# Banded and roped attention: a ring of five stacked units, split parts in two buffers, projections and stacking one step ahead, weights loaded stage by stage

**Profile.** The page is one execution under the profiler, slowest core; times in us unless marked ns, Lnnn a source line. Parts: engine busy times, 40 slices in busy tenths (PEclk is TensorE's granted clock), DMA queues, the critical chain, the costliest instruction groups (busy, mean ns, idle before and its releaser), DMA issues. The chain is left out here.

```text
span 1607.5 us, 28520 instructions
## 1 busy us (share of the span) xinstructions
PE 1297.7 (81%) x9212; PEld 1058.4 (66%) x9212; DVE 1032.0 (64%) x2837; ACT 795.2 (49%) x1946; POOL 591.6 (37%) x973
## 2 busy tenths in 40 slices
PE   1788978899499999999564788864916899779998
PEld 1677755799378888887343566643914777658887
DVE  3666745346487777778586678853335676478776
ACT  1244544110487777777351444542301454457886
POOL 5355650000254444444334010126055666632222
PEclk9998979799699999999786889986956999789999
DMA  6432300000730000000005323201113333022120
GB/s 209 54 47 44 41 2 1 1 1 1 244 98 5 4 5 4 1 2 1 0 1 136 47 46 46 41 11 42 35 35 50 51 51 44 2 54 61 52 60 14
DMA packets 63101, 66.14 MB, mean 41 GB/s; under 512 B 8219, under 2 KB 55260, under 8 KB 62316
## 3 DMA queue, kind: packets, MB, share of 16 engines
q1 hardware_dynamic: 61196, 60.71, 17.9%
q0 software_dynamic: 1760, 3.61, 1.0%
HBM read 31.42 MB, written 12.58 MB: 27 GB/s over the span
## 5 line engine op out<-in xcount | busy, mean ns | idle before, releaser
L2700 POOL TENSOR_SCALAR L_pn<-L_pn,L_rs 128x256 f32<-128x256 f32 x128 | 138.6, 1083 | 191.8 <-DVE L_rs L2722 189.1
L565 DVE TENSOR_REDUCE L_mx<-bank 128x2 f32<-128x384 f32 x256 | 138.9, 552 | 84.4 <-PE bank L322 83.1
L444 ACT ACTIVATE L_pt<-bank 128x384 f32<-128x384 f32 x256 | 124.7, 492 | 131.2 <-PE bank L333 123.4
L507 POOL TENSOR_SCALAR_AFFINE_SELECT L_pt<-L_pt 128x254 f32<-128x254 f32 x256 | 105.1, 411 | 133.7 <-ACT L_pt L444 132.2
L322 PE MATMUL bank<-L_k_stack,L_q_stack 128*128 128x192 f32 x512 | 138.4, 357 | 0.0
L2656 ACT ACTIVATE L_pn<-bank,L_nm 128x256 f32<-128x256 f32 x256 | 119.4, 474 | 23.3 <-DVE L_nm L2745 23.3
L312 PE MATMUL bank<-window_mask,identb 128*128 128x384 bf16 x256 | 92.0, 359 | 48.1 <-DMA L_k_stack<-L_parts 22.4
L2124 DVE TENSOR_TENSOR F_hl<-F_hs,F_hh 128x512 fp32r<-128x512 f32 x128 | 102.1, 823 | 36.1 <-ACT F_hh L2061 35.8
L333 PE MATMUL bank<-L_q_stack,L_k_stack 128*128 128x192 f32 x512 | 106.1, 294 | 6.0 <-DMA L_q_stack<-L_sh 5.6
L1084 DVE TENSOR_REDUCE L_mx<-bank 128x2 f32<-128x512 f32 x128 | 85.5, 681 | 35.2 <-PE bank L799 34.6
L513 POOL TENSOR_SCALAR_AFFINE_SELECT L_pt<-L_pt 128x254 f32<-128x254 f32 x256 | 105.0, 411 | 0.0
(11 more groups left out here) (453 smaller groups left out, 3657.9 us busy)
## 6 DMA issues: line engine op xcount, KB each, us to landing
L_q_stack<-L_parts SPq DMA_DIRECT2D x144, 64.0 KB
L_k_stack<-L_parts SPq DMA_DIRECT2D x144, 64.0 KB
expert_rows<-clear_row SPq DMA_DIRECT2D x8, 1024.0 KB, 10.5
F_gb<-gate_rows SPq DMA_DIRECT2D x32, 256.0 KB, 4.1
L_ct<-in_ctxT SPq DMA_DIRECT2D x32, 128.0 KB, 3.3
place_early<-in_F_W SPq DMA_DIRECT2D x2, 2048.0 KB, 10.7
place_middle<-in_F_W SPq DMA_DIRECT2D x2, 2048.0 KB, 14.1
place_early<-in_F_W SPq DMA_DIRECT2D x1, 1536.0 KB
```

Of the source, the lines that this page charges most:

```text
L444: act.activation(pt[:, n % PR, :, :], src, ACT.Exp, scale=scale).then_inc(p_ready, 1)
L507: g.affine_select(out=far, in_=far, compare_op=ALU.is_ge, fill=0.0, base=-1, pattern=[[WINDOW, TPB], [-1, P - 1]], channel_multiplier=1).t ...
L565: v.tensor_reduce(mx[:, u % 2, h, :], NPS[n % 2][:, 0:TPB * W].rearrange("p (t n) -> p t n", t=TPB), AX.X, ALU.max).then_inc(max_ready, 1)
L2700: g.tensor_scalar(pn[:, n % 4, 0, :], pn[:, n % 4, 0, :], rs[:, n % 4, 0:1], None, ALU.mult).then_inc(norm0_ready, 1)
```

**Starting point.**

| | us |
|---|---|
| median of 3 runs | 1614.24 |
| lowest and highest run | 1607.96, 1618.3 |
| the profiled execution's own time | 1609.27 |
| span of its trace | 1607.5 |

**Computes.**

```python
q = _heads(query @ Wq.T + bq)
k = _heads(key @ Wk.T + bk)
v = _heads(value @ Wv.T + bv)
scores = einsum('bhqd,bhkd->bhqk', q, k) / sqrt(D_HEAD)
local = abs(idx[:, None] - idx[None, :]) <= WINDOW // 2
scores = where(local, scores, -inf)
attn = softmax(scores, axis=-1)
ctx = einsum('bhqk,bhkd->bhqd', attn, v)
return ctx.reshape(B, S, D_MODEL) @ Wo.T + bo
```

**Modification.** The ring gets a fifth slot, with a semaphore for each; the parts get a second buffer. The projection of a batch and its split move one step ahead (batch 1 is projected before the loop), and unit t+2 instead of t+1 is stacked in step t. Two of the slots' constant fills on VectorE move into step 0. The weights of each stage are loaded by an earlier stage or by the attention right before it, the experts' weights in chunks of 256 KB, two transfers a step. Layer 3's value weight, an identity, is no longer loaded but taken from the identity on the chip.

```diff
-RING = 4
+RING = 5
 def banded_attention(c, L, w, gate, next_loads):      # the roped attention in the same way
-    stack_loads = lambda u: 16 * (7 * (u // 2 + 1) - min(u // 2 + 1, RING // 2))
+    stack_loads = lambda u: 16 * sum(7 if n >= RING else 6 for n in range(u % RING, u + 1, RING))
-        parts = sb("parts", [P, 4, S], F32R)
+        parts = sb("parts", [P, 2, 4, S], F32R)
 # SyncE's queue
-                    if t >= 1 and t + 1 < U:
-                        stack(t + 1)
+                    if t + 2 < U:
+                        stack(t + 2)
                     if t >= 1 and t - 1 < U:
                         shift(t - 1)
+                    for s, dst, src in next_loads[2 * t:2 * t + 2]:
+                        sp.dma_start(dst, src).then_inc(s, 16)
 # TensorE
-                    need(pe, sh_ready, 4 * (b - 1))
+                    need(pe, sh_ready, 4 * b - 6)
...
                 project_qk(0)
                 project_v(0)
+                project_qk(1)
...
-                            if even and t // 2 + 1 < B:
-                                project_qk(t // 2 + 1)
+                            if not even and (t + 3) // 2 < B:
+                                project_qk((t + 3) // 2)
 # ScalarE
-                    if b >= 1:
-                        act.wait_ge(stacked[0], stack_loads(2 * b - 2))
-                        act.wait_ge(stacked[1], stack_loads(2 * b - 1))
+                    if b >= 2:
+                        for u in (2 * b - 4, 2 * b - 3):
+                            act.wait_ge(stacked[u % RING], stack_loads(u))
 # GpSimd: the fills of q_stack come ahead of the clearing of semaphores
-                c.clear_spent(g)
                 g.memset(QS[:, 0].bitcast(F32), 0.0).then_inc(q_cleared, 1)
...
+                c.clear_spent(g)
 # VectorE
                 split_low(0)
+                v.memset(KS[:, 1].bitcast(F32), 1.0).then_inc(k_cleared, 1)
                 place_v(0)
-                for r in range(1, RING):
-                    v.memset(KS[:, r].bitcast(F32), 1.0).then_inc(k_cleared, 1)
+                split_low(1)
+                v.memset(KS[:, 2].bitcast(F32), 1.0).then_inc(k_cleared, 1)
...
+                        if t == 0 and h in (3, 6):
+                            v.memset(KS[:, 2 + h // 3].bitcast(F32), 1.0).then_inc(k_cleared, 1)
...
-                        if h == 6 and even and t // 2 + 1 < B:
-                            split_low(t // 2 + 1)
+                        if h == 7 and not even and (t + 3) // 2 < B:
+                            split_low((t + 3) // 2)
 # roped attention: the 4 MB of the next experts were issued at once in step 0
-                    if t == 0:
-                        for s, dst, src in next_loads:
-                            sp.dma_start(dst, src).then_inc(s, 16)
 # which stage loads what
+        experts0 = Weights("experts0", in_band0)      # 3 + 6 chunks, in the attention of layer 0
+        att1 = Weights("att1", in_experts0)           # also ternary: in the experts of layer 0
+        att2 = Weights("att2", in_wide)               # also route2, att3, route3: in the wide attention
+        experts2 ... in_roped                         # 8 + 8 chunks, in the roped attention
+        experts3 = Weights("experts3", in_band3)      # 8 + 8 chunks, in the attention of layer 3
```

More of the change, by code:

```diff
@@ L57, in __init__ @@
         self.ones = sb("ones", [P, P])
-        self.zrow = sb("zrow", [2, S])
+        self.zrow = sb("zrow", [P, S])
         self.mhalf = sb("mhalf", [P, NT])
@@ L194, in _, with banded_attention @@
                     m.then_inc(xT_ready, 1)
-def banded_attention(c, L, w, gate):
+def banded_attention(c, L, w, gate, next_loads):
     nc = c.nc
@@ L221, in banded_attention @@
             "gated_bias", "biased"))
-    ct_in, stacked = [ct_in0, ct_in1], [stacked0, stacked1]
+    ct_in, stacked = [ct_in0, ct_in1], [sem(f"stacked{r}") for r in range(RING)]
     with ExitStack() as own:
@@ L318, in scores @@
                     if h == 0:
-                        pe.wait_ge(stacked[u % 2], stack_loads(u))
+                        pe.wait_ge(stacked[u % RING], stack_loads(u))
                     put_mask(NPS[n % 2])
@@ L353, in turn_max @@
                     need(pe, sh_ready, 2 * u)
-                    if u % 2 == 0:
-                        pe.wait_ge(split_q, 4 * min(B, u // 2 + 2))
-                    else:
+                    if u == 0:
+                        pe.wait_ge(split_q, 8)
+                    elif u % 2 == 1:
+                        pe.wait_ge(split_q, 4 * min(B, (u + 3) // 2 + 1))
                         pe.wait_ge(va_ready, min(B, (u + 1) // 2 + 1))
@@ L463, in _ @@
                     act.wait_ge(s, all_loads)
-                split_q_high(0)
-                split_k_high(0)
+                for b in range(2):
+                    split_q_high(b)
+                    split_k_high(b)
                 for t in range(U + 6):
@@ L481, in _ @@
                             exps(t - 2, h)
-                        if h == 5 and even and t // 2 + 1 < B:
-                            split_q_high(t // 2 + 1)
-                        if h == 6 and even and t // 2 + 1 < B:
-                            split_k_high(t // 2 + 1)
+                        if h == 5 and not even and (t + 3) // 2 < B:
+                            split_q_high((t + 3) // 2)
+                        if h == 6 and not even and (t + 3) // 2 < B:
+                            split_k_high((t + 3) // 2)
             @block.gpsimd
             def _(g):
+                g.memset(QS[:, 0].bitcast(F32), 0.0).then_inc(q_cleared, 1)
+                g.memset(QS[:, 1].bitcast(F32), 0.0).then_inc(q_cleared, 1)
+                g.memset(va[:], 1.0).then_inc(zeroed, 1)
+                for r in range(2, RING):
+                    g.memset(QS[:, r].bitcast(F32), 0.0).then_inc(q_cleared, 1)
                 c.clear_spent(g)
-                g.memset(QS[:, 0].bitcast(F32), 0.0).then_inc(q_cleared, 1)
-                g.memset(va[:], 1.0).then_inc(zeroed, 1)
-                for r in range(1, RING):
-                    g.memset(QS[:, r].bitcast(F32), 0.0).then_inc(q_cleared, 1)
                 for s, all_loads in w["loaded"]:
@@ L650, with __init__ @@
     STEPS = 12
-    def __init__(self, c, place):
+    def __init__(self, sb, place):
         part = iter(np.cumsum([0, NT * E, NT * E, (NT + 1) * E, P]))
@@ L658, in __init__ @@
         self.ltri = at(P, next(part))
[L659 to L665, removed]
+        self.order8 = sb("route_order", [P, E])
+        self.region = sb("route_region", [P, E])
+        self.m1 = sb("route_max", [P, TPB])
+        self.tmp = sb("route_tmp", [P, TPB, E])
+        self.slotf = sb("route_slotf", [P, NT])
+        self.slot = sb("route_slot", [P, NT], I32)
+        self.total = sb("route_total", [P, E])
 def roped_attention(c, L, w, gate, next_loads, w2, R, QS, KS):
@@ L685, in roped_attention @@
     SHIFT_ROW = 3 * DH
-    stack_loads = lambda u: 16 * (7 * (u // 2 + 1) - min(u // 2 + 1, RING // 2))
+    stack_loads = lambda u: 16 * sum(7 if n >= RING else 6 for n in range(u % RING, u + 1, RING))
     pre = f"L{L}_"
     sem = lambda n: c.sublayer_sem(pre + n)
-    (ct_in0, ct_in1, proj_q, proj_v, split_q, va_ready, stacked0, stacked1, n_ready, max_ready, shT_ready, sh_ready,
+    (ct_in0, ct_in1, proj_q, proj_v, split_q, va_ready, n_ready, max_ready, shT_ready, sh_ready,
      shifted, t_ready, p_ready, pv_ready, o_ready, trT_ready, rc_ready, cn_ready, cnT_ready, cnT_copied,
@@ L720, in roped_attention @@
         route_out = MISC[:, S:S + TPB * E].rearrange("p (t e) -> p t e", e=E)
-        w1h, w1l = (x[:, 0:2].rearrange("p r h n -> p (r h n)") for x in (QS, KS))
+        w1h, w1l = (x[:, 1:3].rearrange("p r h n -> p (r h n)") for x in (QS, KS))
         batch = lambda b: slice(TPB * b, TPB * (b + 1))
@@ L786, in project_v @@
                     pe.wait_ge(k_turned, 2 * b + 2)
+                    need(pe, sh_ready, 4 * b - 4)
                     for t in range(TPB):
@@ L827, in turn_max @@
                     pe.wait_ge(max_ready, (u + 1) * HU)
+                    need(pe, sh_ready, 2 * u)
                     pe.wait_ge(va_ready, min(B, (u + 1) // 2 + 1 + (u + 1) % 2))
+                    if u % 2 == 1:
+                        pe.wait_ge(k_turned, 2 * min(B, (u + 3) // 2 + 1))
                     for t in range(TPB):
@@ L915, in _ @@
                             pv(t - 2, 0)
-                        if h == 5 and t % 2 == 0 and t // 2 + 1 < B:
-                            project_qk(t // 2 + 1)
+                        if h == 5 and t % 2 == 1 and (t + 3) // 2 < B:
+                            project_qk((t + 3) // 2)
                         if h == 6 and t % 2 == 0 and 0 <= b4 < B:
@@ L934, in split_q_high @@
                     act.wait_ge(proj_q, b + 1)
[L935 to L938, removed]
+                    if b >= 2:
+                        for u in (2 * b - 4, 2 * b - 3):
```

(104 more changed lines are left out.)

48 lines of the change are left out of this document (20 added, 28 removed).

**Forecast.** TensorE was taken to bound the changed stages, so its vanished waits come off nearly one for one: 1614 - 11 - 18 - 12 + 7 = 1580 us, between 1557 and 1600; faster by over 1% 0.84.

**After the run.** Slower: a run takes 0.55% more time than it did.

The change makes the kernel a little slower: 1620.94 us (median of 20 runs, 1613.81 to 1628.86) against 1613.53 us (20 runs, 1606.83 to 1619.61). The ratio is 1.0055, 95% interval 1.0039 to 1.0071. The execution profiled took 1625.39 us.

A forecast was written before the change was run, and what follows sets the result against it.

The forecast's parts named there:

- three waits named as gains: TensorE's waits at the start, for the clearing of shift rows and for first stacks: 11, 18 and 12 us to go.
- The start: Layer 0's first projection, without the list of later weights ahead, starts at 20 instead of 31.3 us: 11 us gained.
- The waits for the clearing of shift rows: Twelve TensorE waits, 19.1 us; stacking a step earlier gives seven transfers two steps to land: 18 us gained.
- The first stacks: Six TensorE waits, 37.1 us; each layer's first stays, early projection removes two of 7.8 and one of 9.4: 12 gained.
- What is given back: Two VectorE fills between step 0's maxima in three layers, and a little less clock for denser TensorE: 4 and 3 us lost.
- The clock: Part of the loss: a denser TensorE may be granted a little less clock; 3 us put to it.
- The strongest way to a slower kernel: 256 KB chunks delay shift rows, 4.1 us in each of 21 steps: 86 us against 41 gained, 1659 us; held unlikely.
- the second gain: Stacking a step earlier gives seven transfers two steps to land; waits for clearing of shift rows nearly all go: 18 us.

**Why the prediction was wrong.**

Forecast were 1580 us and a faster kernel; measured were 1620.94 us, 0.55% slower. The three waits named as gains went or shrank, by more than was said; a wait that takes their place was not seen.

The main cause of the outcome is the place of the shift in SyncE's queue. In the changed kernel SyncE issues the seven transfers of the stack of unit t+2 (they lay its queries and keys into the ring) at the start of step t, some 0.65 us each, and the shift of unit t-1 (two small transfers that add its negated maxima), ready in that time, goes out behind them some 3.1 us late in the even steps; the next step needs it, and the even steps have become short (7.7 us). TensorE then waited 41.1 us in 12 waits for shift rows, against 5.6 us before; ten of the 12, 33.5 us, stand behind such a late shift. With the order of the two turned around and nothing else the kernel took 1559.92 us, ratio 0.9673 to the kernel before, and the wait fell to 3.8 us.

Point by point:

- The start: 11 us were forecast by leaving the list of later weights out of the way; the first projection came 12.3 us earlier. Right. With the new loading alone the kernel took 1607.13 us, 5 us faster than before; each banded attention became 2 to 3 us longer in its trace, and the rest of the difference stays open.
- The waits for the clearing of shift rows: 18 us of 19.1 were to go; all went, but without an earlier shift most of this was no gain. In the trace of before ten of these twelve waits have a second one, for the shift rows, right behind them, as in the rows below: 1.84 us and, half a us of work later, 0.66 us. If only the first goes and the shift rows land when they did, the second takes its time over, 2.5 us here (an estimate). Stacking earlier does nothing for the shift.
- The first stacks: 12 of 37.1 us were to go; 25 went, as the first stacks of the banded attentions too came sooner (waits of at most 4.6 instead of 7.8 us).
- What is given back: 7 us, for two fills and a denser TensorE at a lower clock. This term failed: it put nothing for the shift rows. In its place stood 36 us more of waiting for shift rows (5.6 to 41.1), 15 us more for VectorE's maxima (11.2 to 26.2 us, of which 12 in the roped attention; why wasn't tested), and 19.5 us more busy time of TensorE for the same products. The traces' sum: -12 - 19 - 25 + 36 + 15 + 19.5 = +14.5, where the spans of the two profiled executions differ by 16 (the medians by 7).
- The clock: it was to fall because TensorE gets denser, which no run shows: with the shift sent first TensorE was busy 132.14 of 140.15 us of the first attention at a clock of 0.99, in the changed kernel 144.00 of 170.84 at 0.87. It fell where TensorE had stood still: full clock up to a wait of 3.4 us, half clock for the 5.2 us behind it, with the same pair of products at 0.83 instead of 0.50 us. With nine idle products put into the wait the clock of the banded attentions rose from 0.87 to 0.94, and the kernel took 1609.03 us, 12 less, with more work. The Trainium skill, "TensorE: Matmul & The Clock Gate", section "HAM oscillation — how this bites in real kernels", tells of the same pattern, a wait for a transfer in every tile after which every tile starts at the lower clock; this trace agrees, with 0.50 behind the wait.
- The strongest way to a slower kernel, chunks of weights that delay the shift rows, had the right victim but the wrong cause. In layer 0 the waits were about as long after the last chunk (2.9 to 3.6 us) as up to it (3.1 and 3.8), and with the chunks left in their steps and the shift sent first 3.8 of the 41.1 us were left. Only in the first wait of each attention (7.6 us together), where the shift wasn't sent late, may chunks have had a part.

The step that failed is the second gain: that stacking a step earlier gives the seven transfers two steps to land, so that 18 us of waiting go, with nothing set against it. That holds for the stack; what stands behind it in the same queue was not asked, and there 36 us more of waiting came. The trace of before had the rows:

```profile
137.35 0.41 DVE L573 SCALAR_TENSOR_TENSOR L_sh<-bank,L_sh 8x256 fp32r<-8x256 f32 x1
...
140.17 1.37 SPq L272 DMA_DIRECT2D L_q_stack<-L_sh  x2
...
145.40 0.32 PE L312 MATMUL bank<-window_mask,identb 128*128 128x384 bf16 x1 [1.84 <-DMA L_q_stack<-zrow]
...
146.58 0.71 PE L333 MATMUL bank<-L_q_stack,L_k_stack 128*128 128x192 f32 x2 [0.66 <-DMA L_q_stack<-L_sh]
```

There too the stack (issued from 135.37 to 140.07) went ahead of the shift and held it up by 2.4 us, but in a step of some 10 us, and TensorE's waits for shift rows stayed at 0.7 us or less. The change also moved the projection and the splitting into the odd steps, and the even ones, in which stack and shift now meet, shrank to 7.7 us.

That it is the place in SyncE's queue, and not mainly the traffic of the stack, was shown by letting ScalarE issue the shift while SyncE still stacked first: 1576.57 us and 14.6 us of waits, 44 of the 61 us. The Trainium skill, "DMA: Bandwidth & Descriptors", section "Issuing engines are not separate DMA queues", says that transfers of several issuing engines run on the same DMA engines and that a second one saves only the time that the issue takes. It calls that time usually small beside the transfer; here the seven issues took 4.7 us and held the shift up by some 3.1 us. By that section the 44 us are issue time and what follows from it; ten shifts some 3.1 us late are 31 us (an estimate), without the lower clock behind the waits. The runs agree with it but don't show it, as the shift also left the order of SyncE's transfers. The other 17 us stay open between the stack's traffic and ScalarE's own cost.

**What to carry to other kernels.**

When a bulk transfer is moved earlier in a queue, list what it now stands in front of: the small transfer whose data come late and are needed soon goes first, and the bulk that has two steps of slack goes behind it. Before a wait is counted as a gain, look at the wait right behind it, which may take its time over. Work that is moved from one kind of step into another shortens the one that it leaves, and with it the time that everything issued there has to land. A wait of TensorE is to be priced with what follows it at the lower clock, here 3.4 us of stillness and then 5.2 us at half speed.

**What the runs showed of the hardware.**

The lower clock followed shorter waits too. In the kernel before, a wait of 1.86 us for the clearing of shift rows was followed by a granted clock of 0.51 for 6.35 us (with one more wait of 0.45 us in it), another of 1.81 us by 0.71 for 5.92 us. The timeline before at that place and its stretch:

```profile
101.65 0.37 PE L312 MATMUL bank<-window_mask,identb 128*128 128x384 bf16 x1 [1.86 <-DMA L_q_stack<-zrow]
...
103.45 0.83 PE L322 MATMUL bank<-L_k_stack,L_q_stack 128*128 128x192 f32 x2
```

```profile
101.65:108.00 6.35, 5.89 (x26) 5.42 (x26) 2.97 (x9) 1.78 (x4) 2.27 (x6) 0.51 0.38 50
```

So the waits of before cost more than their own length too, which may be a part of why the kernel with the shift first (1559.92 us) came out below the 1580 us that the sum of waits gave. And nine products with the same weight, which the trace shows loaded nine times, took 1.64 us together, while each alone shows 0.34 us in the rows: durations of single products overlap, and can't be added up.
